# Front of a graph layer: six one-hot slots, split norm factors, five early runs, and a projection with a summed shift

## The chip, the cores and the metric

The kernel runs on one core of one Trainium2 chip. Its metric is the device time of one execution in microseconds (us). A core has five engines, each with its own queue, that wait for one another through semaphores: PE (TensorE, the matmuls), ACT (ScalarE), DVE (VectorE), POOL (GpSimd) and SP (SyncE, which here issues most transfers).

## What is computed

The layer takes 1250 nodes with 1024 features and 20000 edges that come sorted by `dst`. Cut to what matters here:

```python
xn = layernorm(x)
# branch 1, over the edges
h = xn @ W;  e = exp(-leaky_relu(al[src] + ar[dst]));  g = elu(segment_sum(e * h[dst], src) / rowsum)
# branch 2, linear attention with 16 heads
x2 = layernorm(xn) * ln1_g + ln1_b
q, k, v = x2 @ wq + bq, x2 @ wk + bk, x2 @ wv + bv
kp, qp = cos and sin of (k @ proj, q @ proj)
y = xn + (qp @ (kp.T @ v)) @ wo + bo
y = y + relu(layernorm(y, ln2_g, ln2_b) @ w1 + b1) @ w2 + b2
x = x + g + y
x = x + quantised feed forward of layernorm(x)
```

The layer norm before `w1` has a gain and a shift for each of its 1024 columns. The kernel multiplies the gain into `w1`; the shift becomes one vector, `ln2_b @ w1 + b1`, which is added to the hidden units.

## The kernel before, in words

Nodes go in ten tiles of 125 rows. A product in full precision is made of three faster ones: each operand is split into a high part (a copy that ACT writes in the matmul's type) and a low part (the rest, which DVE or POOL subtracts), and PE sums low times high, high times low and high times high. Orders are written out by hand, engine by engine; no scheduler moves anything. Each function below is a block of its own, and all engines pass from one to the next together.

**The front** (`count_and_second_norm`) does three things beside one another.

- It turns the edge list into a table of counts. Edges come in 160 chunks of 125, and the table in 20 *windows* of 125 keys. For each chunk of a window DVE writes two one-hot matrices (`hot_s`, L474, and `hot_k`, L476), and PE multiplies them into the window's two banks of PSUM (L575, two matmuls a chunk). A small matmul with zeros (L590) ends a window, ACT copies the counts out (`keep_counts`, L342), and SP stores them. How many chunks a window has is read from a register: one chunk, a loop of three at a time, then two. There are three one-hot slots (`HOT`), used in a ring: DVE waits until PE has used the chunk three back. In the trace the windows 0 to 19 have 39, 18, 12, 12, six times 9, 6, 9 and eight times 6 chunks, 198 in all.
- It makes `x2` for each tile: statistics on ACT (L329 to L333), the norm factors of all ten tiles on POOL (26 small steps, L307 to L321), normalising on ACT (`normalise`, L347), eight transposes on PE (L537), gain and shift with the high part on ACT (`affine`, L358 and L363) and the low part on DVE (`keep_lo`, L453). The table `AFTER` puts the transposes of tile i behind window i+1; ACT and DVE follow one and two windows later.
- It starts the products of the first pair of heads. One *run* is a third of the nodes (418 or 416 columns) times one 128x128 piece of a weight for each of eight k, three matmuls a k, so 24 (L554). The table `RUNS` spreads the three runs of the values and half of the first run of the keys (84 matmuls) over the windows 6 to 17.

**The attention** (`linear_attention_and_node_features`) goes over eight pairs of heads. Its prologue ends the first pair's keys (L1681), transposes the values (L1707), and makes the first two *phases*, the keys times the projection matrix (L1723). That matrix is loaded in this block and prepared by POOL in five steps (L1182 to L1189); PE waits for the fifth ahead of its first phases:

```python
pe.wait_ge(s_prep, 5)
key_phases(0, 0)
```

From phases, DVE takes whole turns away, ACT takes sine, cosine and their high part, POOL or DVE the low part, and PE accumulates keys times values (L1747) in a loop over the pairs.

**The projection** (`project_attention`) multiplies each tile of the attention by `wo`: `products(i)`, 48 matmuls of 512 columns (L2161). Tile i needs the high and low parts of its attention (`attention_hi` on ACT, L129, which waits until the products of tile i-2 are done, and `attention_lo` on DVE, L133) and a free place in PSUM, so the sum of tile i-2: `residual` on ACT (L2025), the bias on POOL (L2076), `add` on DVE (L2107), `stats` on ACT (L2041). Between the products of the tiles 1 and 2 stands the shift of the second norm: for each of 4 pieces of the hidden units and each of 8 k a matmul in plain f32 whose moving side is one column (L2172). ACT and DVE also split `w1` into its parts here (L2055, L2131).

## Time and profile before

| | before |
|---|---|
| time, median of 3 runs (lowest to highest) | 1197.4 us (1196.35 to 1198.54) |
| the profiled execution's own time | 1196.34 us |
| its span, first to last instruction | 1194.2 us |
| PE busy | 1143.5 us, 96% |
| DVE, ACT, POOL busy | 744.5, 706.9, 326.1 us |
| end of the last window of the front | 139.79 us |
| first matmul of the attention | 142.36 us |
| PE busy in the front's last ten windows, 97.13 to 139.79 | 39.75 of 42.66 us |
| PE busy in the projection, 877.31 to 1004.00 | 126.69 of 126.69 us |
| mean granted clock of PE, whole span | 0.991 |

Time stands in us from the span's start. A row of a timeline begins with an instruction's start and duration; what ended the engine's idle time before it stands in brackets. Matmuls overlap, so the distance between two starts, not a duration, tells how fast they follow. A plain f32 matmul leaves two records: 32 of L2172 show as 64. The granted clock is the share of PE's full 2.4 GHz; 0.50 is 1.2 GHz.

### The profile page before, as it was taken

How to read it: one execution, taken by the hardware profiler on the slowest of the kernel's cores; microseconds unless marked ns; L12 is line 12 of the kernel's file. 1: busy time of each engine (PE TensorE's matmuls, PEld its weight loads, DVE VectorE, ACT ScalarE, POOL GpSimd, SP SyncE). 2: the span in 40 equal slices, each digit the busy share in tenths (PEclk: the TensorE clock that was granted, in tenths of full speed). 3: DMA queues.
4: the chain of work that ended last, by engine and by line, in shares of the span. 5: the costliest groups of instructions: out<-in, count | busy, mean ns of one | idle time of the engine just before them, and what ended most of it. 6: DMA issues, size and time to landing. Idle time of an engine off the chain costs nothing. (4 is left out here: it accounts for less than half of the span.)

```text
span 1194.2 us, 19300 instructions
## 1 busy us (share of the span) xinstructions
PE 1143.5 (96%) x6673; PEld 1007.8 (84%) x6673; DVE 744.5 (62%) x1291; ACT 706.9 (59%) x1080; POOL 326.1 (27%) x294
## 2 busy tenths in 40 slices
PE   4899899999999999999899999999999999999997
PEld 2456699999999999999778878999988888887784
DVE  7998645655656556666774777777764222655646
ACT  8696287777787877777875343333344432554554
POOL 1300133424242424242122110666624331211100
PEclk9999999999999999999999999999997999999999
DMA  9001220202020202020537467233253323612103
GB/s 231 17 27 33 69 54 2 74 0 74 0 74 0 74 0 74 0 74 12 185 123 232 144 198 221 51 91 90 80 193 103 104 74 117 193 35 70 35 1 103
DMA packets 73893, 99.46 MB, mean 83 GB/s; under 512 B 27561, under 2 KB 54985, under 8 KB 73326
## 3 DMA queue, kind: packets, MB, share of 16 engines
q1 hardware_dynamic: 70378, 86.11, 25.8%
q0 software_dynamic: 3456, 12.58, 3.5%
q8 instruction: 35, 0.57, 0.2%
q14 instruction: 24, 0.19, 0.1%
HBM read 77.04 MB, written 21.63 MB: 83 GB/s over the span
## 5 line engine op out<-in xcount | busy, mean ns | idle before, releaser
L1178 POOL TENSOR_TENSOR cos_sin_lo<-cos_sin,cos_sin_hi 125x1024 fp32r<-125x1024 f32 (+1 forms) x40 | 95.7, 2392 | 224.2 <-ACT cos_sin_hi L1290 224.2
L1681 PE MATMUL rows_in_psum<-x,mix_hi_q 128*128 128x416 f32 (+1 forms) x384 | 104.0, 352 | 0.0
L1681 PE MATMUL rows_in_psum<-x,mix_hi_k 128*128 128x416 f32 (+1 forms) x376 | 101.8, 352 | 0.0
L879 PE MATMUL rows_in_psum<-h_hi,a_lo 125*125 125x342 f32 x300 | 96.4, 321 | 4.9 <-POOL a_lo L712 3.0
L1785 PE MATMUL rows_in_psum<-x,xt_hi 128*125 128x512 f32 x320 | 100.7, 396 | 0.0
L575 PE MATMUL rows_in_psum<-hot_s,hot_k 125*125 125x314 bf16 x396 | 88.5, 329 | 12.6 <-DVE hot_k L476 11.5
L879 PE MATMUL rows_in_psum<-h_lo,a_hi 125*125 125x342 f32 x300 | 95.7, 319 | 0.0
L879 PE MATMUL rows_in_psum<-h_hi,a_hi 125*125 125x342 f32 x300 | 95.7, 319 | 0.0
L1681 PE MATMUL rows_in_psum<-x,mix_hi_v 128*128 128x416 f32 (+1 forms) x336 | 91.3, 353 | 0.0
L575 PEld LDWEIGHTS rows_in_psum<-hot_s,hot_k 125*125 125x125 bf16 x396 | 42.1, 140 | 57.0 <-DVE hot_k L476 55.7
L1290 ACT ACTIVATE cos_sin_hi<-cos_sin 125x1024 fp32r<-125x1024 f32 (+1 forms) x80 | 83.7, 1047 | 8.3 <-PE rows_in_psum L1763 6.6
L474 DVE TENSOR_SCALAR hot_s<-iota_s,ends 125x628 bf16<-125x628 f16 x198 | 75.4, 381 | 10.5 <-PE rows_in_psum L575 6.4
L1513 DVE TENSOR_SCALAR whole_turns<-rows_in_psum 125x512 f32<-125x512 f32 (+1 forms) x80 | 54.6, 682 | 39.9 <-PE rows_in_psum L1733 37.7
L2161 PE MATMUL rows_in_psum<-wo_rest,at_hi 128*125 128x512 f32 x280 | 76.7, 396 | 0.0
L1275 ACT ACTIVATE cos_sin<-part_turn 125x512 f32<-125x512 f32 (+1 forms) x80 | 50.0, 625 | 44.0 <-DVE part_turn L1515 43.1
L1681 PEld LDWEIGHTS rows_in_psum<-x,mix_hi_q 128*128 128x128 f32 x384 | 72.1, 188 | 0.7
L1681 PEld LDWEIGHTS rows_in_psum<-x,mix_hi_k 128*128 128x128 f32 x376 | 70.7, 188 | 0.6
L1785 PEld LDWEIGHTS rows_in_psum<-x,xt_hi 128*125 128x125 f32 x320 | 59.5, 186 | 13.7
L1785 PE MATMUL rows_in_psum<-x,xt_lo 128*125 128x512 f32 x160 | 65.4, 409 | 5.2 <-DVE x L1523 5.1
L1681 PE MATMUL rows_in_psum<-x,mix_lo_k 128*128 128x416 f32 (+1 forms) x188 | 66.4, 353 | 2.4 <-PEq L162 2.4
L1519 DVE TENSOR_TENSOR cos_sin_lo<-cos_sin,cos_sin_hi 128x1000 fp32r<-128x1000 f32 (+1 forms) x40 | 63.1, 1579 | 8.5 <-ACT cos_sin_hi L1290 8.0
L1681 PE MATMUL rows_in_psum<-x,mix_lo_q 128*128 128x416 f32 (+1 forms) x192 | 67.7, 353 | 0.3 <-DVE xt_lo L1541 0.3
(344 smaller groups left out, 3093.2 us busy)
## 6 DMA issues: line engine op xcount, KB each, us to landing
x_in<-in_x_dram SPq DMA_DIRECT2D x31, 448.0 KB
attn_dram<-attn_t SPq DMA_DIRECT2D x8, 625.0 KB, 4.1
at_in<-attn_dram SPq DMA_DIRECT2D x10, 500.0 KB, 4.7
x_in<-gnn_dram SPq DMA_DIRECT2D x10, 448.0 KB
mix_in_v<-in_L_mix_wv_dram SPq DMA_DIRECT2D x8, 512.0 KB, 6.1
mix_in_k<-in_L_mix_wk_dram SPq DMA_DIRECT2D x8, 512.0 KB, 4.8
mix_in_q<-in_L_mix_wq_dram SPq DMA_DIRECT2D x8, 512.0 KB, 6.9
f_in<-in_L_ffn_w_gate_dram POOLq DMA_DIRECT2D x8, 512.0 KB, 4.5
```

What stands on the lines that cost most here:

```text
L474: dve.tensor_scalar(hot_s[:, slot, :], iota_s[:], ends[:, at, 0:1].rearrange("p a b -> p (a b)"), None, ALU.is_equal)
L575: last = pe.matmul(p_cnt[0:T, t % TURNS, n, 0:w], hot_k[:, slot, 0:T], hot_s[:, slot, a:a + w], start=start, stop=(stop and n == 0))
L879: last = pe.matmul(p_o[0:T, i % 2, n, 0:H_COLS], stationary(left, i, d), right[:, d, cols], start=(d == 0 and m == 0), stop=(d == NT - 1 a ...
L1178: pool.tensor_tensor(full(cs_lo, k), full(cs, k), f32(full(cs_hi, k)), ALU.subtract).then_inc(s_cslo[0], 1)
L1275: act.activation(step_view(cs, k, 1), rows(part, k), ACT.Sin, scale=TWO_PI)
L1290: act.activation(full(cs_hi, k), full(cs, k), ACT.Copy).then_inc(s_cshi, 1)
L1513: dve.tensor_scalar(flat(whole, k), flat(p_p, k), MAGIC, -MAGIC, ALU.add, ALU.add).then_inc(s_whole, 1)
L1519: dve.tensor_tensor(full(cs_lo, k), full(cs, k), f32(full(cs_hi, k)), ALU.subtract).then_inc(s_cslo[1], 1)
L1681: last = pe.matmul(p_w[:, n, 0:w], left[which][:, k, :], right[:, k, a:a + w], start=(k == 0 and m == 0), stop=(k == K8 - 1 and m == 2))
L1785: last = pe.matmul(p_h(i)[:, n, :], left[i % 2][:, k, :], right[:, k, n * 512:(n + 1) * 512], start=(k == 0 and m == 0), stop=(k == K8 - 1 ...
L2161: last = pe.matmul(p_o[i % 2][0:T, n, :], left[i % 2][:, k, :], right[:, n * 512:(n + 1) * 512], start=(k == 0 and m == 0), stop=(k == K8 ...
```

## The change

**Front.** The one-hot slots are six, three for even and three for odd windows. DVE writes the first three chunks of a window without a wait for each: it waits once, until PE has finished the window before the last. From the fourth chunk on each still waits for the chunk three back in the same window. All chunks of a window now stand in groups of three, and two matmuls with zeros end it. The norm factors are made in two parts, tiles 0 to 3 and 4 to 9, 26 steps each. Tile i is transposed behind window i-1 or i (tables `TURNED` and `LOWS`), tiles 1, 3 and 5 in other banks. Five runs, V0, K0, V1, V2, K1, 120 matmuls, stand behind the windows 6 to 19, nine matmuls behind each and three behind the last. ACT and DVE keep K0's result in the front. Tables lie at other addresses.

**Attention.** Its prologue has only the third run of the keys left, 24 matmuls instead of 60.

**Projection.** DVE sums shift times `w1` over the eight k (128x512, eight operations, two behind each `add` from tile 1's to tile 4's), and PE adds over the partitions with four f32 matmuls against a column of ones, behind the products of tile 5. The attention of the tiles 2 and 3 is loaded early, and each later one two tiles ahead. On ACT and DVE the parts of the attention's tile 2 stand ahead of those of `w1`, and tile 1's residual behind them.

```diff
-        AFTER = {w: (w - 1,) if 1 <= w < 1 + NT else () for w in range(WINDOWS)}
-        FIRST_WINDOWS = 2
-
-        RUNS = {6: ((0, 0, 2),), 7: ((0, 2, 4),), 8: ((0, 4, 6),), 9: ((0, 6, 8),), 10: ((1, 0, 2),), 11: ((1, 2, 5),), 12: ((1, 5, 8),),
-                13: ((2, 0, 3),), 14: ((2, 3, 6),), 15: ((2, 6, 8),), 16: ((3, 0, 2),), 17: ((3, 2, 4),)}
-        VALUES_KEPT = {10: 0, 13: 1, 16: 2}
-        KEYS_LOW = 14
+        FIRST_TILES = 4
+        OTHER_BANKS = (1, 3, 5)
+        TURNED = {0: (0, 1), 1: (2,), 2: (3,), 3: (4,), 4: (5,), 5: (6,), 7: (7,), 8: (8,), 9: (9,)}
+        LOWS = {1: (0,), 2: (1,), 3: (2,), 4: (3,), 5: (4,), 6: (5,), 7: (6,), 9: (7,), 10: (8,), 11: (9,)}
+
+        V0, V1, V2, K0, K1 = (VALUE, 0), (VALUE, 1), (VALUE, 2), (KEY, 0), (KEY, 1)
+        RUN_BANK = {V0: 0, K0: 1, V1: 0, V2: 0, K1: 1}
+        RUNS = {6: ((V0, 0, 3),), 7: ((V0, 3, 6),), 8: ((V0, 6, 8), (K0, 0, 1)), 9: ((K0, 1, 4),), 10: ((K0, 4, 7),),
+                11: ((K0, 7, 8), (V1, 0, 2)), 12: ((V1, 2, 5),), 13: ((V1, 5, 8),), 14: ((V2, 0, 3),), 15: ((V2, 3, 6),),
+                16: ((V2, 6, 8), (K1, 0, 1)), 17: ((K1, 1, 4),), 18: ((K1, 4, 7),), 19: ((K1, 7, 8),)}
+        ENDED = {8: V0, 11: K0, 13: V1, 16: V2}
+        DONE_AT = {V0: 1, K0: 2, V1: 3, V2: 4, K1: 5}
+        KEYS_KEPT = 12
+        VALUES_LOW, KEYS_LOW = 4, 8
...
+            factors(0, 0, FIRST_TILES)
+            factors(RSTD_STEPS, FIRST_TILES, NT)
...
-            for t in range(FIRST_WINDOWS):
-                if t == 1:
-                    act.wait_ge(s_rstd, RSTD_STEPS)
-                    for i in range(2):
-                        normalise(i)
+            act.wait_ge(s_rstd, RSTD_STEPS)
+            for i in range(FIRST_TILES):
+                normalise(i)
+            keep_counts(0)
+            act.wait_ge(s_gb, 1)
+            affine(0)
+            affine(1)
+            keep_counts(1)
+            mix_high(VALUE)
+            affine(2)
+            keep_counts(2)
+            act.wait_ge(s_rstd, 2 * RSTD_STEPS)
+            for t in range(3, 7):
+                normalise(t + 1)
+                affine(t)
                 keep_counts(t)
-                if t == 0:
-                    for which in range(3):
-                        act.wait_ge(core.mix_loaded[which], 16)
-                        act.activation(core.mix_hi[which][:], core.mix_in[which][:], ACT.Copy).then_inc(core.mix_hi_ready[which], 1)
-            act.wait_ge(s_gb, 1)
-            for t in range(FIRST_WINDOWS, WINDOWS):
-                for i in AFTER[t - 1]:
-                    if i + 2 < NT:
-                        normalise(i + 2)
-                    affine(i)
-                if t in VALUES_KEPT:
-                    keep_values(VALUES_KEPT[t])
+            mix_high(KEY)
...
+                    own = t % 2 * HOT
+                    dve.wait_ge(s_used, dve.snap(past_windows, min_val=0, max_val=DONE_MOST) + HOT)
+                    dve.reg_mov(past_windows, done)
+                    for j in range(HOT):
+                        onehots(first + j, own + j)
+                    dve.reg_add(done, done, HOT)
                     with dve.Fori(first + HOT, past, HOT) as g:
-                        before = dve.snap(done, min_val=0, max_val=DONE_MOST)
+                        before = dve.snap(done, min_val=HOT, max_val=DONE_MOST)
                         for j in range(HOT):
-                            onehots(before + j + 2, g + j, (j + 1) % HOT)
+                            dve.wait_ge(s_used, before + (j + 1))
+                            onehots(g + j, own + j)
...
-                window_onehots(1)
-                for t in range(2, WINDOWS):
-                    if t == 3:
+                for t in range(1, WINDOWS):
+                    window_onehots(t)
+                    for i in LOWS.get(t, ()):
+                        keep_lo(i)
+                    if t == VALUES_LOW:
                         mix_low(VALUE)
                     if t == KEYS_LOW:
                         mix_low(KEY)
-                    for i in AFTER[t - 2]:
-                        keep_lo(i)
-                    window_onehots(t)
+                    if t == KEYS_KEPT:
+                        keep_key(K0)
...
+                    own = t % 2 * HOT
+                    before = pe.snap(done, min_val=0, max_val=DONE_MOST)
+                    for j in range(HOT):
+                        chunk(before + (j + 1), own + j, start=(j == 0))
+                    pe.reg_add(done, done, HOT)
                     with pe.Fori(first + HOT, past, HOT):
-                        before = pe.snap(done, min_val=0, max_val=DONE_MOST)
+                        before = pe.snap(done, min_val=HOT, max_val=DONE_MOST)
                         for j in range(HOT):
-                            chunk(before + j + 2, (j + 1) % HOT)
+                            chunk(before + (j + 1), own + j)
                         pe.reg_add(done, done, HOT)
-                    before = pe.snap(done, min_val=0, max_val=DONE_MOST)
-                    for j in range(1, HOT):
-                        chunk(before + j + 1, j, stop=(j == HOT - 1))
-                    pe.reg_add(done, done, HOT)
-                    pe.matmul(p_cnt[0:T, t % TURNS, 1, 0:2], zeros[:], zero_rows[:, 0:2], start=False, stop=True).then_inc(s_tile, 1)
+                    for n in range(2):
+                        last = pe.matmul(p_cnt[0:T, t % TURNS, n, 0:2], zeros[:], zero_rows[:, 0:2], start=False, stop=True)
+                    last.then_inc(s_tile, 1)
...
-                for t in range(1, WINDOWS):
-                    count_window(t)
-                    for i in AFTER.get(t, ()):
-                        transposes(i)
+                for t in range(WINDOWS):
+                    if t:
+                        count_window(t)
                     for part in RUNS.get(t, ()):
                         first_run(*part)
+                    for i in TURNED.get(t, ()):
+                        transposes(i)
...
-            key_run(0, 0, half, K8)
             transpose_v(0, 0)
-            key_run(0, 1)
+            key_run(0, 2, 0, 3)
             transpose_v(0, 1)
             pe.wait_ge(s_prep, 5)
             key_phases(0, 0)
-            key_run(0, 2, 0, half)
+            key_run(0, 2, 3, 6)
             transpose_v(0, 2)
             key_phases(0, 1)
-            key_run(0, 2, half, K8)
+            key_run(0, 2, 6, K8)
...
             core.load_wo(sp, K8 - 1)
+            core.load_attention(sp, 2, 0)
...
+            sp.wait_ge(s_alo, 2)
+            core.load_attention(sp, 3, 1)
             sp.wait_ge(s_gnn, 1)
             core.move(sp, core.gnn_dram[LAST], gnn, core.gnn_stored[LAST % 2])
             core.load_x(sp, 1, 1)
             for i in range(2, NT):
-                sp.wait_ge(s_alo, i - 1)
                 sp.wait_ge(s_x1, i - 1)
-                core.load_attention(sp, i, i % 2)
                 core.load_x(sp, i, i % 2)
+                if i + 2 < NT:
+                    sp.wait_ge(s_alo, i + 1)
+                    core.load_attention(sp, i + 2, i % 2)
...
-            residual(1)
+            attention_hi(2)
             for k in range(K8):
                 act.wait_ge(s_raw[2 + k // 2], 32)
                 act.activation(core.w1_hi[:, k, :], w1_raw(k), ACT.Copy, scale=g2[:, k:k + 1]).then_inc(s_whi, 1)
-                if k == K8 // 2:
-                    attention_hi(2)
+            residual(1)
...
-            add(0)
+            def shift_times_w1(k):
+                if k == 0:
+                    dve.tensor_scalar(shift_sum[:], w1_raw(k), b2c[:, k:k + 1], None, ALU.mult).then_inc(s_shift, 1)
+                else:
+                    dve.wait_ge(s_shift, k)
+                    dve.scalar_tensor_tensor(shift_sum[:], w1_raw(k), b2c[:, k:k + 1], shift_sum[:], ALU.mult, ALU.add).then_inc(s_shift, 1)
+
+            core.attention_lo(dve, 2)
             for k in range(K8):
+                if k == 2:
+                    add(0)
                 dve.wait_ge(s_whi, k + 1)
                 dve.scalar_tensor_tensor(core.w1_lo[:, k, :], w1_raw(k), g2[:, k:k + 1], f32(core.w1_hi[:, k, :]), ALU.mult,
                                          ALU.subtract).then_inc(s_wlo, 1)
-                if k == K8 // 2:
-                    core.attention_lo(dve, 2)
-            dve.wait_ge(s_c, 1)
-            dve.tensor_tensor(core.c1[:], p_c, b1c, ALU.add).then_inc(s_ck, 1)
             for i in range(2, NT):
                 if i > 2:
                     core.attention_lo(dve, i)
                 add(i - 1)
+                if i in (2, 3, 4, 5):
+                    shift_times_w1(2 * i - 4)
+                    shift_times_w1(2 * i - 3)
+                if i == 6:
+                    dve.wait_ge(s_c, 1)
+                    dve.tensor_tensor(core.c1[:], p_c, b1c, ALU.add).then_inc(s_ck, 1)
                 if i == 8:
                     for n in range(2):
                         keep_zt_lo(n)
...
-            for n in range(W1_PARTS):
-                pe.wait_ge(s_raw[2 + n], 32)
-            pe.wait_ge(s_hp, 1)
-            for f in range(F4):
-                for k in range(K8):
-                    last = pe.matmul(p_c[:, f:f + 1], w1_raw(k)[:, f * 128:(f + 1) * 128], b2c[:, k:k + 1], start=(k == 0),
-                                     stop=(k == K8 - 1))
-            last.then_inc(s_c, 1)
+            def sum_of_shift():
+                pe.wait_ge(s_hp, 1)
+                pe.wait_ge(s_ones, 1)
+                pe.wait_ge(s_shift, K8)
+                for f in range(F4):
+                    last = pe.matmul(p_c[:, f:f + 1], shift_sum[:, f * 128:(f + 1) * 128], ones[:], start=True, stop=True)
+                last.then_inc(s_c, 1)
...
+                if i == 5:
+                    sum_of_shift()
...
```

In the first place that the prediction speaks of, PE in the projection, this stands in a row before, at the border of the tiles 1 and 2 (`wo_first` is k = 0 of a tile, `columns` the shift):

```order
L2161 MATMUL rows_in_psum<-wo_rest,at_lo 125x512 x2
L2161 MATMUL rows_in_psum<-wo_rest,at_hi 125x512 x4
L2172 MATMUL rows_in_psum<-columns,raw_weights 128x1 x32
L2161 MATMUL rows_in_psum<-wo_first,at_lo 125x512 x2
L2161 MATMUL rows_in_psum<-wo_first,at_hi 125x512 x4
```

And now, at the border of the tiles 5 and 6:

```order
L2230 MATMUL rows_in_psum<-wo_rest,at_lo 125x512 x2
L2230 MATMUL rows_in_psum<-wo_rest,at_hi 125x512 x4
L2241 MATMUL rows_in_psum<-ones,shift_times_w 128x1 x4
L2230 MATMUL rows_in_psum<-wo_first,at_lo 125x512 x2
L2230 MATMUL rows_in_psum<-wo_first,at_hi 125x512 x4
```

The 32 matmuls are gone from between tiles 1 and 2, and four stand between tiles 5 and 6.

The second place is SP's queue in the projection. Before, behind its loads of `wo`, tile 0 of x and the bias (`rows` is the last tile of the edge branch, which is stored, and the x right behind it is tile 1):

```order
L2000 DMA raw_weights<-in_L_mix_w_dram 128x2x512 x4
L90 DMA gnn_dram<-rows 112x1024
L91 DMA gnn_dram<-rows 13x1024
L90 DMA x_in<-in_x_dram 112x1024
L91 DMA x_in<-in_x_dram 13x1024
L115 DMA at_in<-attn_dram 128x8x125
```

And now, from the block's start:

```order
L113 DMA last_wo_raw<-in_L_mix_wo_dram 128x1024
L116 DMA at_in<-attn_dram 128x8x125
L91 DMA gnn_dram<-gnn 112x1024
L92 DMA gnn_dram<-gnn 13x1024
L91 DMA x_in<-in_x_dram 112x1024
L92 DMA x_in<-in_x_dram 13x1024
L91 DMA bo<-in_L_mix_bo_dram 112x1024
L92 DMA bo<-in_L_mix_bo_dram 13x1024
L2055 DMA raw_weights<-in_L_mix_w_dram 128x2x512 x4
L116 DMA at_in<-attn_dram 128x8x125
L91 DMA gnn_dram<-rows 112x1024
L92 DMA gnn_dram<-rows 13x1024
```

Two loads of the attention (`at_in`, tiles 2 and 3) came in ahead of the store of `rows` and of tile 1 of x.

The third place is PE from the last chunks of window 19 into the attention. Before:

```order
L575 MATMUL rows_in_psum<-hot_s,hot_k 125x314 x2
L573 REGISTER_ALU
L575 MATMUL rows_in_psum<-hot_s,hot_k 125x314 x2
L590 MATMUL rows_in_psum<-zero_rows,zeros 125x2
L162 UNCONDITIONAL_BRANCH
L1672 UNCONDITIONAL_BRANCH
L1681 MATMUL rows_in_psum<-x,mix_lo_k 128x418
L1681 MATMUL rows_in_psum<-x,mix_hi_k 128x418 x2
```

And now:

```order
L625 MATMUL rows_in_psum<-hot_s,hot_k 125x314 x2
L638 ISA
L634 COMPARE_AND_BRANCH
L640 MATMUL rows_in_psum<-zero_rows,zeros 125x2 x2
L604 MATMUL rows_in_psum<-x,mix_lo_k 128x416
L604 MATMUL rows_in_psum<-x,mix_hi_k 128x416 x2
L163 UNCONDITIONAL_BRANCH
L1723 UNCONDITIONAL_BRANCH
L1758 MATMUL rows_in_psum<-ident,v_t 125x128 x3
L1732 MATMUL rows_in_psum<-x,mix_lo_k 128x416
L1732 MATMUL rows_in_psum<-x,mix_hi_k 128x416 x2
```

K1's last three matmuls (the rows of L604 are two of them and one) close the front, and the attention begins with the transposes of the values and the keys' third run; the rest of K0 (418 columns) and K1 (416 columns) no longer stands there.

## Rows read from the trace of the kernel before

**Rows 1.** The page, busy time of each engine over the span.

```profile
PE 1143.5 (96%) x6673; PEld 1007.8 (84%) x6673; DVE 744.5 (62%) x1291; ACT 706.9 (59%) x1080; POOL 326.1 (27%) x294
```

**Rows 2.** Timeline of PE, projection, tiles 1 to 3: start, duration, instruction.

```profile
888.53 0.63 PE L2161 MATMUL rows_in_psum<-wo_first,at_lo 128*125 128x512 f32 x2
...
899.68 11.55 PE L2172 MATMUL rows_in_psum<-columns,raw_weights 128*128 128x1 f32 x64
911.09 1.20 PE L2161 MATMUL rows_in_psum<-wo_first,at_lo 128*125 128x512 f32 x2
...
924.39 0.63 PE L2161 MATMUL rows_in_psum<-wo_first,at_lo 128*125 128x512 f32 x2
```

**Rows 3.** Stretches of PE: length, busy (records), granted clock, DMA share, GB/s.

```profile
40.00:42.00 2.00, 2.00 (x9) 0.54 0.00 0
140.00:142.00 2.00, 0.00 (x0) 1.00 0.17 49
905.00:910.00 5.00, 5.00 (x25) 0.50 0.01 4
```

**Rows 4.** Timeline of PE and DVE, front, window 13 and the run ahead.

```profile
112.40 0.44 PE L554 MATMUL rows_in_psum<-x,mix_lo_v 128*128 128x416 f32 x1
...
114.20 0.97 PE L575 MATMUL rows_in_psum<-hot_s,hot_k 125*125 125x314 bf16 x6
...
114.80 0.38 DVE L474 TENSOR_SCALAR hot_s<-iota_s,ends 125x628 bf16<-125x628 f16 x1 [0.88 <-PE rows_in_psum L575]
...
116.73 0.16 PE L590 MATMUL rows_in_psum<-zero_rows,zeros 125*125 125x2 bf16 x1
```

**Rows 5.** Waits of DVE in the front: us in total, times, longest.

```profile
DVE hot_s L474 <- PE rows_in_psum L575: 6.4, 17, 0.9
DVE x L453 <- ACT x L363: 3.1, 6, 0.9
```

**Rows 6.** Timeline of PE and POOL, the front's end and the attention's prologue.

```profile
139.79 0.17 PE L590 MATMUL rows_in_psum<-zero_rows,zeros 125*125 125x2 bf16 x1
...
142.36 0.43 PE L1681 MATMUL rows_in_psum<-x,mix_lo_k 128*128 128x418 f32 x1 [2.41 <-PEq L162]
...
148.07 0.46 POOL L1189 TENSOR_TENSOR proj_both<-proj_hi 128x128 fp32r<-128x128 f32 x1
...
149.87 0.36 PE L1723 MATMUL rows_in_psum<-proj_hi,k_lo 128*125 128x256 f32 x1
...
157.79 2.42 POOL L1178 TENSOR_TENSOR cos_sin_lo<-cos_sin,cos_sin_hi 125x1024 fp32r<-125x1024 f32 x1 [9.26 <-ACT cos_sin_hi L1290]
...
161.63 0.40 PE L1747 MATMUL rows_in_psum<-cos_sin_lo,v_both 125*128 125x256 f32 x2
```

**Rows 7.** Timeline of ACT, DVE and POOL, projection, around tile 1's residual.

```profile
897.26 1.23 DVE L2107 SCALAR_TENSOR_TENSOR rows<-rows_in_psum,x_in 125x1024 f32<-125x1024 f32 x1 [4.93 <-POOL x_in L2076]
...
900.86 1.24 ACT L2025 ACTIVATE x_in<-x_in,xn_shift,rstd 125x1024 f32<-125x1024 f32 x1 [8.65 <-DMA x_in<-in_x_dram]
...
902.18 2.37 POOL L2076 TENSOR_TENSOR x_in<-x_in,bo 125x1024 f32<-125x1024 f32 x1 [5.02 <-ACT x_in L2025]
...
907.67 1.19 DVE L133 TENSOR_TENSOR at_lo<-at_in,at_hi 128x1000 fp32r<-128x1000 f32 x1
...
908.06 1.15 ACT L2041 ACTIVATE junk<-rows,neg_means 125x1024 bf16<-125x1024 f32 x1
```

**Rows 8.** Timeline of ACT (tile 3's statistics end) and POOL (norm factors, first and last step).

```profile
16.25 0.19 ACT L333 ACTIVATION_READ_ACCUMULATOR junk<-x_rows,neg_means 125x1 f32 x1
...
33.15 0.25 POOL L307 TENSOR_SCALAR variances<-variances 125x10 f32<-125x10 f32 x1 [27.01 <-ACT junk L333]
...
45.59 0.21 POOL L321 TENSOR_TENSOR ln_shift<-xn_shift,rstd 125x10 f32<-125x10 f32 x1
```

**Rows 9.** Timeline of DVE beside a working POOL, at two places.

```profile
33.94 0.37 DVE L474 TENSOR_SCALAR hot_s<-iota_s,ends 125x628 bf16<-125x628 f16 x1
...
862.45 3.39 DVE L133 TENSOR_TENSOR at_lo<-at_in,at_hi 128x1000 fp32r<-128x1000 f32 x1
```

200 lines of the change are left out of this document (119 added, 81 removed).

## The prediction, made before the changed kernel ran

> **What bounds the kernel now.** I read the page first: PE is busy for 1143.5 of 1194.2 us [rows 1]. So a part of the change is worth what it takes from PE's queue, or from PE's few waits, and work of ACT, DVE and POOL counts only where PE waits for it. I then cut the span at the borders of the three changed blocks and read PE's timeline in each.
>
> In the projection PE never waits between 877.31 and 1004.00. The products of tile 1 start at 888.53 and end at 899.68, so a tile takes 11.15 us. Then the 32 shift matmuls stand for 11.41 us, until 911.09, though they have one column each [rows 2]. They run at half clock: the granted clock is 0.50 from 905 to 910, 1.2 instead of 2.4 GHz [rows 3]. The clock comes back only within the next tile, which takes 13.30 us (911.09 to 924.39) instead of 11.15 [rows 2].
>
> In the front, from window 10 on, PE and DVE take turns. Window 13 shows it [rows 4]. PE runs nine matmuls of a run in 1.80 us (112.40 to 114.20), meanwhile DVE fills three slots. At 114.20 PE takes these three chunks, DVE sees the first slot free at 114.80 after a wait of 0.88 us and makes the last three, and the window ends at 116.73. From run to window's end that is 4.33 us, and each further matmul in a run makes it 0.2 us longer. In all DVE waits 6.4 us for PE's slots and 3.1 us for high parts from ACT [rows 5].
>
> In the attention's prologue PE works without a gap from 142.36 to its first product of keys and values at 161.63. It would wait for two things if it came earlier: the projection matrix, which POOL ends at 148.07 + 0.46 = 148.53 (PE asks at 149.87, 1.3 us later), and the first low part of sines and cosines, ready at 157.79 + 2.42 = 160.21 [rows 6].
>
> **Projection.** Removed: 11.41 us of shift matmuls and the 2.15 us by which tile 2 was slow, 13.56 us. Added: four such matmuls, eight records. At the 0.18 us a record of the old ones (11.55 / 64, mostly at half clock) they take 1.4 us; I take 1.5. Their price lies between 0.7 (full clock) and 3.7 (1.5 and a second slow tile of 2.15). Net -12.1.
>
> What was hidden by those 11.4 us is asked for at once. Products of tile 2, now at 899.68, need tile 0's sum and tile 2's parts. The sum was at 897.26 + 1.23 already [rows 7], and I leave it there. The parts of tile 2 are loaded first of all and split right behind tile 0's residual, so about 894.5. Tile 3, at 899.68 + 11.15 = 910.83, hangs on tile 1 of x: it lands at 900.86, POOL adds the bias from 902.18 to 904.55 [rows 7], DVE adds until 905.9, statistics on ACT take 1.5 (the square alone 1.15), the high part 1.0 and the low part 1.2 [rows 7], so 909.6. That is 1.2 us early. The eight additions on DVE (at about 0.7 us, half of a full `add`) fill its idle time of several us a tile: nothing. From tile 4 on loads run two tiles ahead: nothing. SP's queue has two loads of the attention ahead of that tile of x. DMA must move 1 MB more by then, while SP waits for the edge branch's last tile anyway; I take nothing, at most 4 us.
>
> **Front.** Up to the end of window 19 the runs have 117 matmuls instead of 84. 33 at 0.19 us (1.71 to 1.80 us for nine) are +6.3 us, and all of it shows where PE and DVE take turns. Regained are DVE's 3.1 us of waits for ACT [rows 5], as tiles are normalised from about 33 us instead of 45.8: POOL needs 12.6 us for its 26 steps (33.15 to 45.80) [rows 8], and can begin the first four tiles at 16.25 + 0.19 = 16.4, when their statistics are done [rows 8]. Regained too is the stretch at half clock around 40 us (0.54 [rows 3]), some 0.7 us, since transposes now fill the gap ahead of window 1. The six slots give nothing: when PE is in a run, DVE has three chunks of the next window ready before and after, and the fourth waits for the first of its own window in both. Second zero matmuls and the loop's end behind the last chunk may cost 0.1 us a window, which I leave out. Sum: +2.5 us for the end of window 19. Bounds: -4 (DVE's 6.4 us of slot waits go too) and +6.3 (nothing regained). The last three matmuls run while ACT copies window 19's counts and SP stores them, inside the 2.57 us between 139.79 and 142.36 [rows 6]: nothing.
>
> **Prologue.** 36 of 60 matmuls are gone, 6.8 us of PE's time, but not all of it comes out. I count from the block's first instruction at 142.36. Before: 19.27 us to the first product of keys and values. After: PE has nine matmuls and two transposes, 2.3 us, and then waits until 148.53, so 6.17 from the start, for POOL. From its first phases on it had 11.76 us to go (149.87 to 161.63) and has nine matmuls less, 1.7: 10.05. Together 16.2, so -3.05 us. Low parts of sines come 10.34 us after the phases began (149.87 to 160.21), some 0.7 less now that DVE has no key to keep in between: 6.17 + 9.65 = 15.8, just in time. The wait removed (PE's work) is replaced by one for the projection matrix, 3.9 us.
>
> That wait lies behind 2.4 us of idle and 2.3 us of work. Around 40 us the clock was at 0.54 after a gap of 1.5 us ahead of window 1; at 140 to 142, idle throughout, it stayed at 1.00 [rows 3]. I take it that it falls here, and that this costs what such a stretch of 4 us costs, 1.7 us. The Trainium skill (TensorE: Matmul & The Clock Gate, "Why this matters for your kernels") says that an idle gap between bursts of matmuls brings the clock back to half. The trace bears it out at one of two gaps; by the rule the sum has the 1.7, without it it has not.
>
> **Sum.** -12.1 + 2.5 - 3.05 + 1.7 = -10.9 us. The profiled execution took 1196.34, so 1185.4; the median of the runs lies 1.06 above it, at 1197.4, and I predict 1186.5.
>
> **Rivals.**
> *The clock does not fall in the prologue.* For it: 2.4 us of idle at 140 left it at full. Against it: more idle is close together here. 1184.8.
> *Tile 1 of x comes late in the projection.* For it: 1 MB ahead of it and only 1.2 us to spare. Against it: SP issues it only when the edge branch's last tile is ready, and by then the earlier loads have landed. 4 us late are 3 us of waiting: 1189.5.
> *The four f32 matmuls slow the clock as the 32 did.* 1.5 us more and a slow tile, 2.15: 1190.1. Against it: the 32 stood for 11 us.
> *Six slots do let DVE run ahead*, so the code doesn't do what I read. Then a late window costs PE's own work, 0.97 + 0.9 + 1.8 us instead of 4.33, and nine windows win 6 us: 1180.5. Against it: chunk four waits for the count of chunk one.
> *POOL slows the one-hots.* DVE took 3.39 us for a low part beside POOL's wide additions, and 1.19 without [rows 7, 9]. If the new steps for the first four tiles stretched one-hots so, DVE would lose 8 of 12.6 us in window 0: 1194.7. Against it: beside the very same steps a one-hot took 0.37 us at 33.94 [rows 9]. The Trainium skill (GPSIMD Engine Reference, "1. Specifications") says that GpSimd shares its SBUF interfaces with VectorE and contends with some of its modes. The trace agrees for the wide addition and not for the small steps.
> *The half clock stays* (the other side). If PE, once slow in the prologue, stayed at 1.2 GHz into the loop over the pairs, each us there would cost 0.5. From 25 us on it eats the whole gain; 30 us make 15 instead of 1.7: 1199.8. Against it: after 911.09 the clock came back within one tile.
>
> **Chances.** Forecast 0.42; no fall of the clock 0.27; tile 1 late 0.10; four matmuls slow 0.06; slots 0.04; POOL 0.02; half clock stays 0.03; 0.06 for a front that is off by more than 2 us from my +2.5. What this kernel's measurement can tell from no change is 0.2%, 2.4 us. All cases but the one with the clock that stays (and a corner of POOL's) lie beyond that on the fast side: faster 0.95, same 0.02, slower 0.03. The range 1182.5 to 1190.5 holds the first four cases with the front between 0 and +5.
>
> **What would show it.** PE's products of tile 2 start about 11 us after those of tile 1, the clock is full from 900 on, and four matmuls stand behind tile 5; a gap ahead of tile 3 would show tile 1 late. Window 19 ends near 142.3, and windows from 12 to 18 take 4.3 to 4.5 us each; 3.5 would show that slots matter. PE waits nearly 4 us for POOL's fifth step, and the first product of keys and values comes 16 to 18 us after the block's start. The prediction is wrong if the gain in the projection is under 10 us, or if the front and the prologue together move by more than 4.

## The result and the profile after

| | before | changed |
|---|---|---|
| time, median of 4 runs (lowest to highest) | 1198.0 us (1196.4 to 1200.3) | 1189.5 us (1189.4 to 1190.5) |
| ratio, with its 95% interval | 1 | 0.9933 (0.9915 to 0.9951) |
| the profiled execution's own time, its span | 1196.34, 1194.2 us | 1189.37, 1187.4 us |

The kernel became 8.5 us faster, with an interval of about 6 to 10 us. The forecast was 1186.5 us with a range of 1182.5 to 1190.5: the time lies near the upper end of the range. In the profiled executions 7.0 us are gained where 10.9 were forecast. Cut at the same borders as before, the two traces differ so:

| stretch, us | before | changed | difference | forecast |
|---|---|---|---|---|
| start to the end of window 19 | 139.79 | 144.77 | +5.0 | +2.5 |
| from there to the attention's first matmul | 2.57 | 2.74 | +0.2 | 0 |
| to the first product of keys and values | 19.27 | 17.67 | -1.6 | -1.35 |
| to the projection | 715.68 | 714.81 | -0.9 | 0 |
| projection | 128.28 | 119.07 | -9.2 | -12.1 |
| feed-forward | 188.6 | 188.3 | -0.3 | 0 |

Each row begins where the one above it ends. Two rows carry the miss: 2.5 us in the front and 2.9 us in the projection, 5.4 us together; the other rows give 1.3 us of it back. From the page of the changed kernel, which answers to [rows 1]; PE has 8.3 us less to do:

```profile
PE 1135.2 (96%) x6637; PEld 998.9 (84%) x6637; DVE 755.9 (64%) x1299; ACT 705.0 (59%) x1080; POOL 339.8 (29%) x321
```

**Projection.** PE's timeline answers to [rows 2]. A bracket stands where PE waited.

```profile
879.99 0.70 PE L2230 MATMUL rows_in_psum<-wo_first,at_lo 128*125 128x512 f32 x2 [1.40 <-PEq L661]
...
888.67 0.72 PE L2230 MATMUL rows_in_psum<-wo_rest,at_hi 128*125 128x512 f32 x2 [0.54 <-DVE wo_rest L126]
...
892.05 0.73 PE L2230 MATMUL rows_in_psum<-wo_rest,at_hi 128*125 128x512 f32 x2 [0.34 <-DVE wo_rest L126]
892.62 0.62 PE L2230 MATMUL rows_in_psum<-wo_first,at_lo 128*125 128x512 f32 x2
...
905.25 0.70 PE L2230 MATMUL rows_in_psum<-wo_first,at_lo 128*125 128x512 f32 x2 [1.32 <-DVE rows L2165]
...
916.88 0.72 PE L2230 MATMUL rows_in_psum<-wo_first,at_lo 128*125 128x512 f32 x2 [0.35 <-DVE at_lo L134]
...
950.33 0.95 PE L2241 MATMUL rows_in_psum<-ones,shift_times_w 128*128 128x1 f32 x8
```

The 32 matmuls are gone and the clock stays up, as forecast. But tile 0 takes 12.63 us instead of 11.22, tile 1 with the wait behind it 12.63 instead of 11.15, tile 2 11.63 instead of 11.15. That is 3.4 us more; 2.55 us of it are the four waits in brackets, the rest stands around them. The four matmuls cost 0.8 us (tile 5 takes 11.95 us instead of 11.15), not 1.5. What PE waits for stands in the timeline of the other engines:

```profile
887.39 2.36 DVE L126 TENSOR_TENSOR wo_rest<-raw_weights,wo_rest 128x1024 fp32r<-128x1024 f32 x2 [1.85 <-DMA gnn_dram<-gnn]
...
897.77 2.71 DVE L134 TENSOR_TENSOR at_lo<-at_in,at_hi 128x1000 fp32r<-128x1000 f32 x1 [0.83 <-ACT at_hi L130]
899.38 3.36 POOL L2133 TENSOR_TENSOR x_in<-x_in,bo 125x1024 f32<-125x1024 f32 x1
900.41 3.55 DVE L2198 SCALAR_TENSOR_TENSOR w_lo<-raw_weights,columns,w_hi 128x512 fp32r<-128x512 f32 x2
903.88 1.21 DVE L2165 SCALAR_TENSOR_TENSOR rows<-rows_in_psum,x_in 125x1024 f32<-125x1024 f32 x1
...
912.30 2.63 DVE L2188 TENSOR_SCALAR shift_times_w<-raw_weights,columns 128x512 f32<-128x512 f32 x1
```

DVE waits 1.85 us for a store: the low part of `wo` number 5 goes to a place from which the edge branch is still being stored, and that store (`gnn_dram<-gnn`) now stands behind a load of 500 KB in SP's queue. Later DVE makes the low part of tile 2 and two low parts of `w1` ahead of tile 0's sum (`rows`, L2165), and beside POOL's wide additions they take 2.71 and, the two together, 3.55 us. The sum begins at 903.88 and ends at 905.1; before, it began at 897.26 and ended at 898.5 [rows 7].

**Front.** Timelines of PE and DVE in window 0, of ACT and PE ahead of window 11, and PE in window 12, which answers to [rows 4]:

```profile
33.51 1.41 PE L625 MATMUL rows_in_psum<-hot_s,hot_k 125*125 125x314 bf16 x6 [0.20 <-DVE hot_k L522]
...
33.82 0.38 DVE L520 TENSOR_SCALAR hot_s<-iota_s,ends 125x628 bf16<-125x628 f16 x1
...
34.49 0.38 DVE L520 TENSOR_SCALAR hot_s<-iota_s,ends 125x628 bf16<-125x628 f16 x1
...
37.93 0.22 PE L640 MATMUL rows_in_psum<-zero_rows,zeros 125*125 125x2 bf16 x2
...
104.92 0.74 ACT L360 ACTIVATE x_in<-rows_in_psum 125x314 uint16<-125x314 f32 x2
...
106.48 1.02 PE L625 MATMUL rows_in_psum<-hot_s,hot_k 125*125 125x314 bf16 x6 [1.28 <-ACT x_in L360]
...
110.36 0.22 PE L640 MATMUL rows_in_psum<-zero_rows,zeros 125*125 125x2 bf16 x2
...
114.65 0.22 PE L640 MATMUL rows_in_psum<-zero_rows,zeros 125*125 125x2 bf16 x2
...
144.77 0.22 PE L640 MATMUL rows_in_psum<-zero_rows,zeros 125*125 125x2 bf16 x2
```

The windows 12 to 19 take 4.29 to 4.32 us each (114.65 - 110.36), as forecast. Two things are new. In window 0, at every third chunk DVE takes 0.67 us to the next `hot_s` (33.82 to 34.49) where it mostly takes 0.46; the window ends at 37.93 instead of 36.36 although DVE began 0.44 us earlier. And PE waits 1.28 us for ACT to copy the counts of window 9.

**Start of the attention.** PE's timeline answers to [rows 6], its clock to [rows 3]:

```profile
147.51 0.93 PE L1758 MATMUL rows_in_psum<-ident,v_t 128*125 128x128 f32 x3 [1.86 <-PEq L163]
...
153.57 0.38 PE L1774 MATMUL rows_in_psum<-proj_hi,k_lo 128*125 128x256 f32 x1 [1.87 <-POOL proj_both L1240]
...
165.18 0.40 PE L1798 MATMUL rows_in_psum<-cos_sin_lo,v_both 125*128 125x256 f32 x2
...
179.63 0.46 PE L1732 MATMUL rows_in_psum<-x,mix_lo_v 128*128 128x418 f32 x1 [0.47 <-POOL mix_lo_v L1225]
```

```profile
146.00:148.00 2.00, 0.49 (x2) 0.89 0.27 78
148.00:150.00 2.00, 2.00 (x9) 0.50 0.12 37
...
154.00:156.00 2.00, 2.00 (x10) 0.60 1.10 237
156.00:158.00 2.00, 2.00 (x10) 0.55 1.17 291
```

POOL ends its fifth step 6.0 us after the block's start, as forecast (6.17). PE works there at half clock, twice (ahead of the wait and behind it), so its wait is 1.87 us instead of 3.9, and the first product comes at +17.67 (forecast 17.9).

### The profile page after: what moved, and what is told of

Read it like the earlier page. It is cut to its first block and busy times, and to the rows that moved or that the text cites. A ratio compares the mean times of both kernels' runs of the same rounds, so it can differ in the third digit from the quotient of the medians.

```text
span 1187.4 us, 19182 instructions
## 1 busy us (share of the span) xinstructions
PE 1135.2 (96%) x6637; PEld 998.9 (84%) x6637; DVE 755.9 (64%) x1299; ACT 705.0 (59%) x1080; POOL 339.8 (29%) x321
## 5 line engine op out<-in xcount | busy, mean ns | idle before, releaser
L1732 PE MATMUL rows_in_psum<-x,mix_hi_k 128*128 128x416 f32 (+1 forms) x352 | 97.2, 358 | 0.0
L520 DVE TENSOR_SCALAR hot_s<-iota_s,ends 125x628 bf16<-125x628 f16 x198 | 74.8, 378 | 20.3 <-PE rows_in_psum L625 16.4
L1732 PEld LDWEIGHTS rows_in_psum<-x,mix_hi_k 128*128 128x128 f32 x352 | 67.8, 193 | 0.7
L1527 DVE SCALAR_TENSOR_TENSOR q_both<-rows_in_psum,columns,q_both 64x416 fp32r<-64x416 f32 (+1 forms) x48 | 31.2, 651 | 51.8 <-ACT q_both L1299 51.4
```

The lines of the kernel that those rows point to most:

```text
L520: dve.tensor_scalar(hot_s[:, slot, :], iota_s[:], ends[:, at, 0:1].rearrange("p a b -> p (a b)"), None, ALU.is_equal)
L1732: last = pe.matmul(p_w[:, n, 0:w], left[which][:, k, :], right[:, k, a:a + w], start=(k == 0 and m == 0), stop=(k == K8 - 1 and m == 2))
```

## Experiments

Each run's own comparison with the kernel before has an interval of some 2 us to either side, about as much as most of these edits are worth. So times are given, but the verdicts rest on the stretches of the traces. Most windows and tiles of the same code agree within 0.1 us from trace to trace. There are exceptions: in these kernels with the changed front, window 5 takes 6.45 to 6.98 us; tile 0, as long as the load stands ahead of the store, takes 12.3 to 13.0 us; and from the second pair's first values to the projection the same code takes 699.5 to 700.8 us where no half clock stands behind them. So the start of the projection tells of the blocks ahead of it only to some 1.3 us.

**The projection's change alone** (functions of before, `project_attention` of the changed kernel).

> The kernel before with the changed projection alone; front and attention as before. Theory: the projection's missing gain (9.2 us instead of 12.1) arises inside the projection, from the load of tile 2 ahead of the store of the edge branch, and from the sum of tile 0 behind tile 2's low part; it stands here too, so the projection takes about 119 us instead of 128.3 and the kernel is 9.2 us faster than before, about 1188. Rival: the changed front is to blame (other addresses, another state on entry); then the projection gives its 12.1 us here, the first tile takes 11.2 us, and the kernel is near 1185.3.

Measured: 1187.3 us, ratio 0.9907 (0.9890 to 0.9923). The projection takes 119.20 us (119.07 in the changed kernel), tile 0 12.52. The waits arise in the projection's own change. The span is 1184.3 us, 3.1 less than the changed kernel's: the new front and prologue together cost about as much. Their medians are 2.1 us apart, which the intervals do not tell from nothing.

**The store first.**

```diff
             core.load_wo(sp, K8 - 1)
-            core.load_attention(sp, 2, 0)
             core.move(sp, core.gnn_dram[NT - 2], core.attended[:, 0, :], core.gnn_stored[0])
             core.load_x(sp, 0, 0)
             core.move(sp, bo, spread(inp["L0_mix_bo"], T), s_bo)
+            core.load_attention(sp, 2, 0)
```

> The changed kernel, with the load of the attention of tile 2 put behind the store of the edge branch, tile 0 of x and the bias. Theory of the store: DVE's low part of wo number 5 waits 1.85 us for that store only because the load stands ahead of it; the wait goes or falls below 0.3, the first tile takes 11.2 us instead of 12.6, and the kernel gains 1.4 to 1.9 us (about 1187.8 against 1189.4). Rival: the projection's waits come from the order on DVE alone, or the transfer is bound by bandwidth whatever the order; then the first tile stays at 12.6 and the time within 0.5 us of 1189.4.

Measured: 1188.2 us, 0.9914 (0.9897 to 0.9931). PE and DVE in this kernel:

```profile
881.08 6.90 DVE L126 TENSOR_TENSOR wo_rest<-raw_weights,wo_rest 128x1024 fp32r<-128x1024 f32 x6 [1.69 <-ACT wo_rest L121]
...
891.32 0.63 PE L2230 MATMUL rows_in_psum<-wo_first,at_lo 128*125 128x512 f32 x2
...
903.50 0.70 PE L2230 MATMUL rows_in_psum<-wo_first,at_lo 128*125 128x512 f32 x2 [0.86 <-DVE rows L2165]
```

DVE's low parts run in a row again (6.90 us, six of them), tile 0 takes 11.16 us and the projection 117.2, 1.9 less. The load ahead of the store was the cause of tile 0's wait.

**Store and tile 0's sum first.**

```diff
-            core.attention_lo(dve, 2)
+            add(0)
+            core.attention_lo(dve, 2)
             for k in range(K8):
-                if k == 2:
-                    add(0)
```

> As the run before, and DVE adds tile 0 ahead of the low part of tile 2 and the low parts of w1. Theory: PE's wait of 1.3 us ahead of tile 2 goes too, in all 2.9 us are gained (about 1186.5), and the projection takes 116.2 to 116.7 us. Rival: the low part of tile 2 behind the sum takes its place, since the sum cannot start before POOL's bias, at about 900.8 in the changed kernel's time, and sum and low part take 2.4 us while PE asks at 902.5; then 0.7 us of the wait stay and the gain is 2.2 us.

Measured: 1189.9 us, 0.9920 (0.9904 to 0.9937), and the projection takes 119.17 us again. PE, DVE and ACT, and PE's clock:

```profile
902.94 0.72 PE L2229 MATMUL rows_in_psum<-wo_first,at_lo 128*125 128x512 f32 x2
...
911.40 2.64 DVE L2188 TENSOR_SCALAR shift_times_w<-raw_weights,columns 128x512 f32<-128x512 f32 x1
...
912.89 1.02 ACT L130 ACTIVATE at_hi<-at_in 128x1000 fp32r<-128x1000 f32 x1
...
914.75 1.19 DVE L134 TENSOR_TENSOR at_lo<-at_in,at_hi 128x1000 fp32r<-128x1000 f32 x1
...
916.00 0.72 PE L2229 MATMUL rows_in_psum<-wo_first,at_lo 128*125 128x512 f32 x2 [1.76 <-DVE at_lo L134]
```

```profile
915.00:920.00 5.00, 4.00 (x12) 0.71 0.60 161
```

The wait ahead of tile 2 is gone (902.94, no bracket) and comes back ahead of tile 3: 1.76 us, with a lower clock behind it (0.71 from 915 to 920), and tile 3 takes 12.80 us. On DVE two of the shift's additions, 3.35 us, stand ahead of tile 3's low part (911.40 to 914.75). But the low part also needs tile 3's high part, and ACT ends that only at 913.91, behind the statistics of tile 1. So the additions alone held the low part up by 0.84 us, less than half of the wait; the rest is ACT's. Neither theory had this; both were read at tile 2 only.

**Old counting loops**: the ring of before, and then the same loops with six slots. The cut shows DVE's side of the ring; PE's loops, and the single matmul with zeros at a window's end, are those of before too.

```diff
-                    dve.wait_ge(s_used, dve.snap(past_windows, min_val=0, max_val=DONE_MOST) + HOT)
-                    dve.reg_mov(past_windows, done)
-                    for j in range(HOT):
-                        onehots(first + j, own + j)
-                    dve.reg_add(done, done, HOT)
+                    onehots(dve.snap(done, min_val=0, max_val=DONE_MOST) + 1, first, 0)
                     with dve.Fori(first + HOT, past, HOT) as g:
...
+                    for j in range(1, HOT):
+                        onehots(before + j + 1, first + j, j)
```

> The changed kernel with the counting loops of before on PE and DVE: three one-hot slots in a ring, one chunk, a loop of three, two chunks. Theory: window 0 is 2.0 us slower in the changed kernel because of these loops (DVE takes 0.67 us instead of 0.46 to 0.51 where one round of its loop passes into the next); with the old loops window 0 takes 19.7 us instead of 21.7, and the windows 12 to 19 stay at 4.3 us, so the kernel gains about 2.0 us (1187.4). Rival one: POOL's 26 new steps beside window 0 are to blame; nothing changes, 1189.4. Rival two: the six slots do work in the late windows; then these get longer here, up to 0.5 us each, and the kernel is slower by up to 2 us in spite of window 0.

> The changed kernel with the counting loops of before (one chunk, a loop of three, two chunks, each waiting for the chunk three back), but with six slots, three for even and three for odd windows. The ring of three slots took 19.7 us to the end of window 0 instead of 21.7 and lost 1.3 us again in the later windows. Theory one, the loops decide both: the place where a loop's round ends costs DVE 0.2 us in window 0 with the new loops, and the one wait for a window's first three chunks gains 0.05 us in each late window; then this kernel is like the ring: window 0 ends near 36.0, window 19 near 144.1. Theory two, the slots decide the later windows: window 0 ends near 36.0 and the windows 12 to 19 take 4.30 us each, window 19 ends near 142.9.

Measured: 1189.1 us, 0.9919 (0.9903 to 0.9936) with the ring, 1189.0 us, 0.9921 (0.9904 to 0.9937) with six slots. Window ends of the ring, then of six slots with the old loops:

```profile
35.99 0.16 PE L638 MATMUL rows_in_psum<-zero_rows,zeros 125*125 125x2 bf16 x1
...
144.12 0.16 PE L638 MATMUL rows_in_psum<-zero_rows,zeros 125*125 125x2 bf16 x1
```

```profile
35.84 0.16 PE L640 MATMUL rows_in_psum<-zero_rows,zeros 125*125 125x2 bf16 x1
...
144.35 0.16 PE L640 MATMUL rows_in_psum<-zero_rows,zeros 125*125 125x2 bf16 x1
```

The loops decide both ends: in window 0 the old ones win 1.9 and 2.1 us (POOL's 26 new steps stand beside it in all three kernels), later the new ones win 1.3 and 1.7 us in 19 windows (4.30 against 4.35 us each from window 15 on), so all in all the old loops end window 19 only 0.4 to 0.65 us earlier. With the old loops six slots do no better than three. That is no test of the slots in the new loops: in the old ones each chunk waits for the one three back, whatever the number of slots, and the one wait per window that replaces three needs the six. How much of the 1.3 us comes from that wait, and how much from the form of the loop, these runs do not separate. Why the new loops are slow in window 0 and not in window 1 (18 chunks, 10.30 us with them and 10.33 with the ring) is open.

**Second run of the keys back in the attention.**

```diff
-                16: ((V2, 6, 8), (K1, 0, 1)), 17: ((K1, 1, 4),), 18: ((K1, 4, 7),), 19: ((K1, 7, 8),)}
+                16: ((V2, 6, 8),)}
...
             transpose_v(0, 0)
+            key_run(0, 1)
             key_run(0, 2, 0, 3)
```

> The changed kernel with the second run of the keys (24 matmuls) back in the attention's prologue, behind the first transposes. The windows 17 to 19 lose their runs: 4.31 - 3.73 and twice 4.30 - 2.74 us, so the front ends 3.7 us earlier. Theory of the cover: in the prologue PE waits 1.87 us for the projection matrix, so of the run's 4.6 us only 2.7 show; the kernel is 1.0 us faster than the changed one. Rival, the clock: the prologue stands at half clock, the run takes 0.35 us a matmul, 8.4 us, of which 1.9 are covered; then it is 2.8 us slower. If the clock stays at full as it did before, the first product of keys and values comes about 2 us after its place of the first theory less the half clock's 2 us, and the gain is 3 us.

Measured: 1191.1 us, 0.9931 (0.9914 to 0.9949). The front ends 2.8 us earlier, the first phases come 9.49 us after the block's start instead of 6.06. The clock is 0.50 at 148 to 150 and full from 152 on. The projection starts 2.0 us later than in the changed kernel (881.95 against 879.99), between the two theories; PE then waits 2.03 us for the values of the second pair, of which neither spoke.

**Counts of window 9 copied first.**

```diff
-            affine(9)
-            keep_run(V0)
             keep_counts(9)
+            affine(9)
+            keep_run(V0)
```

> The changed kernel, where ACT copies the counts of window 9 ahead of the gain and shift of tile 9 and of the first values. Theory: PE's wait of 1.28 us ahead of window 11 is only ACT's order (it copied these counts at 104.92 though the window was done at 98.1, and stood idle for 1.97 us before); it goes, window 11 takes 5.9 instead of 7.2 us, and the kernel gains 1.3 us. Rival: PE and DVE take turns anyway and the gap only moves to a wait for one-hots or for the low part of tile 9; then window 19 ends within 0.3 us of 144.8.

Measured: 1188.4 us, 0.9923 (0.9907 to 0.9940). Window 11 takes 5.72 us instead of 7.20 and window 19 ends at 143.51, 1.3 us earlier. The wait was ACT's order alone.

**Projection matrix split in the front.**

```diff
             factors(RSTD_STEPS, FIRST_TILES, NT)
+            pool.wait_ge(core.proj_loaded, 32)
+            pool.tensor_scalar(proj[:], proj[:], 1.0 / (DH ** 0.5 * 2 * 3.141592653589793), None, ALU.mult).then_inc(core.proj_step, 1)
...
-            pe.wait_ge(s_prep, 5)
             key_phases(0, 0)
```

> The changed kernel, with the projection matrix loaded and split in the front, where POOL is idle from 45 us on; only the two sums for the queries stay in the attention. Theory: PE's wait of 1.87 us for POOL goes, and the first product of keys and values comes 15.8 us after the block's start instead of 17.7, so 1.9 us are gained; the stretch at half clock stays, since the idle time between the blocks stays. Rival one: without that second gap the clock comes back earlier too, 14.5 us or less, gain 3 us. Rival two: the low part of sines and cosines, which came 2 us before it was asked for, or the first values' low part is late in its place; gain under 0.7 us.

Measured: 1188.0 us, 0.9912 (0.9895 to 0.9928). The phases start 3.91 us after the block's start, and the first product comes at +13.96, 3.7 us earlier. Rival one stands for that stretch. By the span's own time it is 3.2 us, as the block starts 0.5 us later. But the projection starts at 880.04, where it did (879.99). PE in this kernel, and its clock:

```profile
178.22 0.46 PE L1729 MATMUL rows_in_psum<-x,mix_lo_v 128*128 128x418 f32 x1 [2.04 <-POOL mix_lo_v L1229]
```

```profile
178.00:180.00 2.00, 1.78 (x7) 0.76 0.00 0
180.00:182.00 2.00, 2.00 (x8) 0.50 0.00 0
```

The gain is given back in the first pair: a wait of 2.04 us for the low part of the values' weight, and half clock behind it, which costs 1.6 us (from there to the third run of the values 13.64 us instead of 12.07). From the first phases to this matmul it is 26.29 us here, 26.06 in the changed kernel (153.57 to 179.63) and 26.77 before. Also, POOL's three wide steps fell beside window 1, and DVE's one-hots there show them:

```profile
44.90 0.25 DVE L534 TENSOR_SCALAR hot_k<-iota_k,ends 125x125 bf16<-125x125 f16 x1
...
47.05 0.72 DVE L534 TENSOR_SCALAR hot_k<-iota_k,ends 125x125 bf16<-125x125 f16 x1
```

Window 1 takes 11.03 us instead of 10.30.

**ACT's chain: the same, with two normalisations moved.**

```diff
             sines(0, 1)
-            for i in range(2):
-                normalise(i)
...
             j = LAST_PAIR
+            for i in range(2):
+                normalise(i)
             keep_hi(j, 1)
```

> The changed kernel with the projection matrix split in the front, and with ACT's two normalisations of x (2.36 us) moved from the start of the attention to its last pair. Theory of ACT's chain: from the first phases to the second pair's first values PE is held by ACT (26.1 to 26.8 us in all seven traces, whatever PE does in between): phases, sines, cosines, high parts, then the values' high part and POOL's low part. With 2.36 us less on ACT the wait of 2.0 us for the low part of the values goes, the half clock behind it too (1.6 us), phases to values take 24.3 us or less, and the matrix's 3.7 us stay: the second pair's start comes 3.2 us earlier than in the run with the matrix early alone. Rival: the transfers of the weights or POOL's own order set the low part; then the wait stays near 2 us. In the last pair ACT may be late by up to 2.4 us, which the wait before the node features shows.

Measured: 1186.2 us, 0.9898 (0.9882 to 0.9915). From the first phases to the second pair's values it is now 24.30 us:

```profile
176.27 0.46 PE L1729 MATMUL rows_in_psum<-x,mix_lo_v 128*128 128x418 f32 x1 [0.26 <-POOL mix_lo_v L1229]
```

The second pair starts 3.5 us earlier than with the matrix early alone, and the last pair gives 1.1 us back. So from the first phases on it is ACT, not PE, that sets the pace of the first pair, until ACT has 2.4 us less to do. The run with the mended projection, below, shows the same without any edit here. Its code up to the projection is that of the changed kernel, but in its execution the clock did not fall behind the wait for POOL:

```profile
163.89 0.40 PE L1798 MATMUL rows_in_psum<-cos_sin_lo,v_both 125*128 125x256 f32 x2
...
179.86 0.46 PE L1732 MATMUL rows_in_psum<-x,mix_lo_v 128*128 128x418 f32 x1 [1.99 <-POOL mix_lo_v L1225]
```

```profile
156.00:158.00 2.00, 2.00 (x16) 1.00 1.16 290
```

The first product comes at +16.20 instead of +17.67, and the second pair's values come 26.05 us after the first phases, as in the changed kernel (26.06). The 1.5 us only made the wait longer, 1.99 instead of 0.47 us.

**Projection mended** (store and sum first, ACT makes tile 3's high part ahead of tile 0's statistics, and the additions come a tile later):

```diff
             residual(1)
+            attention_hi(3)
             stats(0)
...
-                if i in (2, 3, 4, 5):
-                    shift_times_w1(2 * i - 4)
-                    shift_times_w1(2 * i - 3)
+                if i in (3, 4, 5, 6):
+                    shift_times_w1(2 * i - 6)
+                    shift_times_w1(2 * i - 5)
```

> The changed kernel with a mended projection: store of the edge branch and tile 0's sum first (as in the run store and add first), ACT makes the high part of tile 3 ahead of tile 0's statistics, and DVE makes the eight additions of the shift one tile later, behind the low part of tile 3, with the four matmuls behind tile 6. Theory: in the run before, PE's wait ahead of tile 3 (1.76 us and about 1.6 us of half clock behind it) came from what stands on DVE ahead of the low part of tile 3: add, two additions of the shift of which the first took 2.64 us beside POOL, and the late high part. Now no tile waits, tiles take 11.1 to 11.3 us, and the projection takes 115.5 to 116 us instead of 119.1: 3.2 us faster than the changed kernel. Rival: POOL's bias of tile 1, at 905.97 to 908.46, is the bound, as DVE's sum of tile 1 needs it; then tile 3 still waits over 1 us for the low part or the sum, and the gain is under 1.5 us.

> The kernel before with the mended projection alone. If front and projection add up, it takes 128.3 - 115.8 = 12.5 us off the kernel before, the 12.1 us of my forecast for this block, and is 3.3 us faster than the kernel with the changed projection alone: about 1185. If the new front were worth anything to the whole, the changed kernel with the mended projection would be as fast; I expect it 2.5 us behind this one.

Measured: 1188.5 us, 0.9923 (0.9906 to 0.9940) in the changed kernel, 1187.2 us, 0.9907 (0.9891 to 0.9924) in the kernel before. The projection takes 117.1 and 117.2 us, not 115.8. Tile 3 still waits 0.5 and 0.6 us, since its low part ran beside POOL's bias. From the changed kernel with the mended projection:

```profile
910.28 3.31 DVE L134 TENSOR_TENSOR at_lo<-at_in,at_hi 128x1000 fp32r<-128x1000 f32 x1
...
959.70 1.93 PE L2247 MATMUL rows_in_psum<-ident,raw_weights 125*128 125x125 f32 x16 [0.61 <-DVE hidden_bias L2209]
```

The second row is a new wait that my edit made: with the four matmuls behind tile 6, the transposes that follow wait for the bias. The first theory was right on the causes and 1.3 us too good in the sum. The second kernel's median is no lower than that of the change alone (1187.3). Its profiled execution was the slowest of its four (1189.12 us, the others 1186.34 to 1187.21), and its trace shows why that one was slow: window 2 took 8.85 us instead of 6.39, with a clock of 0.51 from 49 to 51, and the first phases came 8.95 us after the block's start instead of 7.51, both in code that this kernel shares with the one before. Such stretches come and go between executions. Why the other three are not nearer the 1185 expected is not shown.

**All mended.** Window 0 with the old loops, window 9's counts first, the matrix split in the front (from window 11 on), normalisations in the last pair, store and sum first, the low part of tile 3 amid those of `w1`, and the additions at the tiles 3 to 5 with the four matmuls behind tile 5 again.

> All that the runs point to, in the changed kernel: window 0 with the old loops and all later windows with the new ones; counts of window 9 copied before tile 9; the projection matrix split in the front, but only once window 11 is kept, as its three wide steps on POOL stretched DVE's one-hots in window 1 (0.25 to 0.72 us each, 0.7 us in all); ACT's two normalisations of x in the last pair; and the projection mended, with the low part of tile 3 ahead of tile 1's sum, and the shift's additions and four matmuls in time for the border of tiles 5 and 6. Theory, that these are five separate causes that add up: window 0 ends near 36.0 and window 19 near 141.5 (144.8 less 1.9 less 1.3); first phases 3.9 us after the block's start, at 148; the second pair 7 us earlier than in the changed kernel (185.5 to 186 instead of 192.8); the last pair gives 1.1 us back; the projection takes 115 to 116 us instead of 119.1; in all 9 to 10 us less than the changed kernel, near 1180, 1.6% under the kernel before. Rival: the old loops' gain in window 0 is lost when the new loops follow (window 1 then falls into the slow pace that window 0 had), 1 to 2 us less; or PE, freed in the first pair, waits again for the weights' low parts, 2 us and a half-clock stretch of 1.6 less.

Measured: 1180.8 us (1180.2 to 1181.0), ratio 0.9857 (0.9841 to 0.9874), 17 us faster than before and some 9 us faster than the changed kernel (by ratio 0.9857 against 0.9933).

```profile
36.09 0.22 PE L670 MATMUL rows_in_psum<-zero_rows,zeros 125*125 125x2 bf16 x2
...
142.37 0.22 PE L684 MATMUL rows_in_psum<-zero_rows,zeros 125*125 125x2 bf16 x2
...
173.01 0.46 PE L1761 MATMUL rows_in_psum<-x,mix_lo_v 128*128 128x418 f32 x1 [0.23 <-POOL mix_lo_v L1261]
...
874.41 0.71 PE L2260 MATMUL rows_in_psum<-wo_first,at_lo 128*125 128x512 f32 x2 [1.42 <-PEq L705]
...
907.93 0.63 PE L2260 MATMUL rows_in_psum<-wo_first,at_lo 128*125 128x512 f32 x2
```

No tile of the projection waits for a part or a sum; it takes 115.60 us, 12.7 us less than before, the 12.1 us of the forecast and 0.6 more. Window 1 is not slow behind an old window 0 (10.30 us), so the first rival falls; the second does too (0.23 us of wait). Window 19 ends 0.9 us later than expected, as window 12 took 5.03 us: POOL's steps stand beside it now.

## Why the prediction was right or wrong

- **By its own signs.** The prediction called itself wrong if the gain in the projection stayed under 10 us. It was 9.2 us, so in the projection it was wrong. The other sign, a front and prologue together off by more than 4 us, did not show: +1.15 was forecast, +3.6 came. The front alone was off by 2.5 us, a case that had been given 0.06.
- **The range held, in part by luck.** The misses in the front and in the projection come to 5.4 us, more than the 4 us that the range had on that side. The time stayed inside because 0.9 us came back in a stretch that was put at nothing and that varies from trace to trace, 0.3 us in the feed-forward, and because the median lies 0.1 us above the profiled execution where I had added 1.06.
- **Projection, removed.** Right: no half clock, tiles of 11.05 to 11.25 us where nothing waits.
- **Projection, the sum of tile 0 ("and I leave it there").** This step failed. I took the sum's time from before, although the change puts a low part and two others ahead of it on DVE. It came 6.6 us later (903.88 against 897.26, of which 2.7 are the later start of the block). Price: the wait of 1.32 us and its surroundings, 1.5 us.
- **Projection, SP's queue.** I looked at the two early loads for what they do to tile 1 of x, as rival and as risk, and not at the store between them. The store is waited for by DVE: 1.4 us in tile 0. Tile 1 of x landed 1.9 us later after the block's start than before and was still not what PE waited for: POOL's bias on it was done at 909.35, and DVE was at `w1`'s low parts until 911.16.
- **Projection, the eight additions, put at nothing.** Wrong at their first place: in the run with store and sum first two of them, 3.35 us, stand ahead of tile 3's low part and hold it up by 0.84 us; the rest of PE's 1.76 us there is the high part, which came 2.3 us later than I had it (913.91 less the block's later start of 3.25, against 908.4). In the changed kernel most of this is hidden behind the waits before it (0.35 us are left). Their size was wrong too: 2.6 us for the first, beside POOL, where I took 0.7.
- **Projection, four matmuls.** 0.8 us for eight records, at full clock (1.00 from 948 to 952), where I took 1.5; the lower bound of 0.7 was nearer. The rival that they slow the clock fell.
- **Front, +6.3 for 33 matmuls and periods of 4.3 us.** The period was right: the windows 12 to 19 take 4.3 us. The price of a matmul was somewhat high: from the end of window 11 to that of window 19 there are 18 more, which at 0.19 us would be 3.4 us, and the stretch grew by 2.6 (34.41 against 31.77).
- **Front, sum +2.5.** It was +5.0. Both things that I called regained came: the clock is 1.00 from 36 to 48, and DVE waits for ACT's high parts no longer. Missing are window 0 (1.9 us, the loops) and the wait for window 9's counts (1.3 us); the rest comes to +1.8. I had left out the loops with 0.1 us a window, as a price for the end of a window; it sits in the rounds of window 0. And I moved ACT's order about without asking when each window's counts are copied.
- **Slots.** That DVE does not run ahead and the late windows stay at 4.3 us was right, and the rival of 3.5 us a window fell. That the slots are worth nothing is shown for the old loops alone. DVE's waits for slots rose from 6.4 us to 16.4 in the front, and cost only where PE waits.
- **Prologue.** The number was near (-1.6 against -1.35), the measure was not the one that counts. I followed PE to the first product of keys and values. The run with the matrix early moved that product by 3.7 us and the projection's start by nothing; the run with two normalisations less on ACT moved it. What counts is when the first phases start (-1.45 us after the block's start), and then ACT's work. In these two traces the changed kernel needs 26.06 us from first phases to the second pair's values and the kernel before 26.77, most of the -0.9 us of the next stretch. I can't call that the change's work: three kernels with the same prologue show 26.70 to 26.76, and the run with the projection's change alone, whose code up to there is that of before, has 714.83 us in this stretch. The 1.7 us of half clock that I charged were hidden behind ACT: where the clock stayed up, the product came 1.5 us earlier (+16.20) and the second pair's values no earlier. In the run with the store first the slow stretch lasted longer, and the second pair's values did come 0.7 us later (26.75 us after the phases). The rule of the Trainium skill that I weighed (TensorE: Matmul & The Clock Gate, "Why this matters for your kernels"), that a gap between bursts brings the clock to half, the trace bears out at this gap: 0.50 from 148 on behind 1.86 us of idle time. It does not at the one of before (1.00 behind 2.41 us), and behind the wait for POOL it came in the changed kernel (0.60 from 154 to 156) and stayed away in the run with the mended projection. So that it fell was not certain, and the rival without the fall, given 0.27, had its +16.2 us in one of seven executions of this code. In the changed kernel the fall cost next to nothing, since ACT was behind.
- **Other rivals.** The clock did not stay at half, and POOL's new factor steps slowed no one-hot in window 0 (0.38 us for the large one). POOL's wider steps do slow them, as the run with the matrix early shows.

In all, the direction was right, and so was where the gain comes from: the shift's matmuls and the half clock behind them. What the change takes back was not: the size was missed by 4 us against the profiled executions, because I priced moved work where it stood before, not behind what it now stands behind, and put a loop's form and a queue's store at nothing.

## What to carry to other kernels

When work is reordered on an engine, list for each instruction that another engine waits for what now stands ahead of it, and price that at its slowest neighbour; a time from the old trace holds only while nothing was put in front. Look at a queue's stores as at its loads: someone may wait for the buffer. And before a gain at the start of a pipeline is counted, find the engine that sets its pace from there on: 3.2 us won for PE were lost again to ACT within one pair, and 2.4 us taken from ACT then let most of them through.

## What the runs showed of the hardware

- DVE beside POOL: a subtraction with two inputs in SBUF took 1.19 us alone and 3.31 us beside POOL's bias of 2.41 us. The small one-hot, with one such input, took 0.25 us alone, 0.38 and 0.72 us beside POOL's steps of 256 columns, and the large one-hot beside it 0.37 us as ever. A multiplication with one tensor input (128x512) took 0.47 us alone and 2.64 us beside the bias. The Trainium skill (GPSIMD Engine Reference, "8. Key points") says that GpSimd contends with DVE's instructions with two SBUF inputs or in a 2-port mode. The trace agrees for the subtraction, and shows that of two one-hots with one tensor input each only one was slowed.
- PE's clock fell to 1.2 GHz behind waits of 2.03 and 2.04 us in the first pair (0.50 at 182 to 184 and at 180 to 182), and each time 12.1 us of work took 13.6. Around a wait of 1.76 us in the projection the granted clock was 0.71 (915 to 920). Behind a wait of 1.99 us in the first pair of a third kernel it stayed at 2.4 GHz, and behind 2.41 us ahead of the attention before the change too. So the length of a wait alone did not tell what followed.
- A plain f32 matmul with one column costs 0.10 to 0.12 us a record at full clock (eight take 0.95 us and move what follows by 0.8), against 0.18 where the clock was mostly at half.
- Seven executions of the kernel before on one chip took 1196.6 to 1200.9 us. One trace shows where such a difference can sit: 2.5 us in a single window at half clock (8.85 us instead of 6.39) and 1.4 us ahead of the first phases.
